# A transformer block on one core: the weights are split inside the first batch's steps, and the bias is read backwards

**Trace summary.** The page is one execution under the profiler, slowest core; times in us unless marked ns, Lnnn a source line. Parts: engine busy times, 40 slices in busy tenths (PEclk is TensorE's granted clock), DMA queues, the critical chain, the costliest instruction groups (busy, mean ns, idle before and its releaser), DMA issues.

```text
span 1919.8 us, 42778 instructions
## 1 busy us (share of the span) xinstructions
PE 1849.5 (96%) x15402; PEld 1723.4 (90%) x15402; DVE 1564.0 (81%) x4704; ACT 1422.7 (74%) x3810; POOL 1006.6 (52%) x1359
## 2 busy tenths in 40 slices
PE   4699999999999999999999999999999999999995
PEld 1499999999999999999999999999999999999994
DVE  3488888888888888888888888888888888888884
ACT  5477777777877777777777777777777777777772
POOL 0255555555555555555555555555555555555553
PEclk9799999999999999999999999999999999999997
DMA  6000000000000000000000000000000000000000
GB/s 217 31 10 5 12 15 15 16 15 7 10 16 15 15 15 13 7 12 15 15 16 15 6 11 16 15 15 15 7 10 15 15 15 15 15 5 11 7 7 12
DMA packets 24886, 34.35 MB, mean 18 GB/s; under 512 B 2449, under 2 KB 17810, under 8 KB 24674
## 3 DMA queue, kind: packets, MB, share of 16 engines
q1 hardware_dynamic: 23906, 28.39, 4.9%
q0 software_dynamic: 768, 3.21, 0.4%
HBM read 23.17 MB, written 8.42 MB: 16 GB/s over the span
## 4 chain that ended last, share of the span: by engine, by line
PE 93%; ACT 2%; DVE 1%; DMA 1%; issue 0%; POOL 0%; SPq 0%; POOLq 0%; DVEq 0%
PE ps L487 52%; PE ps L553 13%; PE ps L532 12%; PE ps L542 11%; PE ps L496 3%; PE ps L504 2%; ACT prob L719 1%; DMA out<-h 0%; DVE prob L841 0%; ACT pT L725 0%; DMA r_rows<-readout_rows 0%; DVE pT L850 0%; ACT L719 0%; DVE normed L811 0%; DVE qk L824 0%
## 5 line engine op out<-in xcount | busy, mean ns | idle before, releaser
L719 ACT ACTIVATE prob<-prob,neg_top 128x255 f32<-128x255 f32 x1024 | 508.2, 500 | 67.2 <-DVE neg_top L841 66.8
L445 POOL TENSOR_TENSOR prob<-prob,inv 128x510 f32<-128x510 f32 x512 | 520.4, 1038 | 65.9 <-DVE inv L855 61.8
L450 POOL CAST oT<-heads 128x256 fp32r<-128x256 f32 x256 | 105.8, 413 | 738.1 <-DVE heads L863 738.1
L487 PE MATMUL ps<-xnT,wqk 128*128 128x256 f32 x3072 | 410.5, 283 | 4.1 <-DVE qk L824 2.3
L850 DVE TENSOR_TENSOR pT<-ps,pT 128x512 fp32r<-128x512 f32 x512 | 352.3, 688 | 60.0 <-ACT pT L725 52.9
L487 PEld LDWEIGHTS ps<-xnT,wqk 128*128 128x128 f32 x3072 | 385.3, 189 | 12.4 <-DVE qk L824 3.0
L841 DVE CUSTOM_DVE_ANT_0 prob<-ps,bias 128x255 f32<-128x255 f32 x1024 | 369.8, 417 | 2.1 <-PE ps L532 2.1
L725 ACT ACTIVATE pT<-ps 128x512 fp32r<-128x512 f32 x512 | 302.9, 592 | 26.6 <-PE ps L542 25.0
L553 PE MATMUL ps<-pT,v 128*128 128x256 f32 x2048 | 294.6, 286 | 1.9 <-DVE pT L850 1.9
L553 PEld LDWEIGHTS ps<-pT,v 128*128 128x128 f32 x2048 | 264.8, 189 | 13.1 <-DVE pT L850 1.4
L542 PE MATMUL ps<-ident,prob 128*128 128x128 f32 x2048 | 265.4, 272 | 0.1
(11 more groups left out here) (93 smaller groups left out, 2491.1 us busy)
## 6 DMA issues: line engine op xcount, KB each, us to landing
xt<-x_cols SPq DMA_DIRECT2D x32, 256.0 KB, 2.7
r_rows<-readout_rows SPq DMA_DIRECT2D x32, 128.0 KB, 3.1
out<-h SPq DMA_DIRECT2D x32, 128.0 KB
out<-h SPq DMA_DIRECT2D x32, 127.0 KB
flipped<-bias_rows POOLq DMA_DIRECT2D x1, 3072.0 KB, 16.5
staged<-w_qk SPq DMA_DIRECT2D x8, 256.0 KB, 5.7
staged<-w_v SPq DMA_DIRECT2D x4, 256.0 KB, 7.7
staged<-w_o SPq DMA_DIRECT2D x4, 256.0 KB, 3.1
```

Of the source, the lines that this page charges most:

```text
L445: pool.tensor_tensor(pr, pr, by, ALU.mult).then_inc(prob_done, 1)
L487: mm = pe.matmul(dst, lhs(a, k), rhs(b, k), start=(start and n == 0), stop=(stop and n == last), skip_group_check=skip)
L719: ex = act.activation(pr, pr, ACT.Exp, bias=neg_top[:, g % 2, hh, t:t + 1], scale=-1.0, accum_out=total[:, g % 2, hh, t:t + 1])
```

**Timings so far.**

| what | value |
|---|---|
| median of 3 runs | 1923.34 us (1923.08 to 1924.71) |
| profiled execution, its own time | 1921.64 us |
| span of the profiled execution | 1919.8 us |
| TensorE busy (matmuls), share of the span | 1849.5 us, 96% |
| VectorE, ScalarE, GpSimd busy | 1564.0, 1422.7, 1006.6 us |
| TensorE's share of the chain that ended last | 93% |
| mean of one biased-score operation on VectorE (line 841) | 417 ns |
| copy of a 128x512 piece to its high half, ScalarE (line 261) | 0.63 us |
| sum of squares of a 128x512 low half, ScalarE (line 256) | 0.64 us, and 0.21 us to read the sum |

**Computes.**

```python
readout, other = x[:, :1], x[:, 1:]                       # 255 tokens a batch
h = gelu(other @ W1 + readout @ W2 + b)
n = layernorm(h)
q, k, v = split_heads(n @ qkv_w.T)                        # 16 heads of 64
scores = q @ k.T * 64 ** -0.5 + bias                      # bias[h, key - query], from 32 buckets
h = h + (softmax(scores) @ v) @ o_w.T
n = layernorm(h)
h = h + (silu(n @ (w_gate/127).T) * (n @ (w_up/127).T)) @ (w_down/127).T
```

**Patch.** The setup block and its closing barrier are gone; its tiles share memory with tiles that are needed only from batch 1 on. The first four weight pieces are split before the first batch's GELU, two more during its layer norm, and the other 21 inside steps 0 to 9. The one-hot table is reversed on the host, the bias table is negated when it is copied, and each pair's window goes from DRAM into the bias tile in its own DMA, with no exchange matmul; VectorE reads it with a stride of -1. The readout term of batch 0 is stored and loaded again on GpSimd's queue. TensorE takes steps 0 to 11 outside the branch and reads the flag behind step 11.

```diff
-    return (bucket[None, :] == np.arange(BUCKETS)[:, None]).astype(np.float32)
+    return (bucket[None, ::-1] == np.arange(BUCKETS)[:, None]).astype(np.float32)
...
-        setup = ExitStack()
-        with setup:
...
-            with nc.Block() as block:
...
-                    pool.dma_start(flipped[:], window).then_inc(flipped_in, 16)
...
-                        pe.matmul(ps[:, 2 + h % 4, 0:WINDOW], exchange[:], flipped[:, h, :],
-                                  start=True, stop=True).then_inc(bias_mm, 1)
...
+        QK_FIRST, V_FIRST, QK_ALL, V_ALL = 4, 6, 10, 12
+        integer_pieces = [n for n, p in enumerate(pieces) if p[3]]
+        PIECES_AT = {0: (6, 7, 8), 1: (9, 10, 11), 2: (12, 13, 14), 3: (15, 16), 4: (17, 18),
+                     5: (19, 20), 6: (21, 22), 7: (23, 24), 8: (25,), 9: (26,)}
...
+        BRANCH_AT = PAIRS + 4
...
             def _(sp):
...
+                def load_piece(n):
+                    if n >= NST:
+                        sp.wait_ge(piece_lo, n - NST + 1)
+                    sp.dma_start(stage(n), pieces[n][0]).then_inc(piece_in[n % NST], 16)
+
+                def load_bias(g):
+                    window = bass.AP(tensor=rel_dram.tensor, offset=2 * g * (REL + 1),
+                                     ap=[[1, P], [REL + 1, 2], [1, WINDOW]])
+                    sp.dma_start(bias[:, 2 * g:2 * g + 2, :], window).then_inc(bias_in[g], 16)
...
-                sp.dma_start(h1[:, 0, :], tok_w[0:P, :]).then_inc(out_free, 16)
-                sp.dma_start(h1[:, 1, :], tok_w[0:P, :]).then_inc(out_free, 16)
...
+                sp.dma_start(w2[:], tok_w[D:2 * D, :].rearrange("(k p) n -> p k n", p=P)).then_inc(r_in, 16)
+                load_x(0)
+                sp.dma_start(w1[:], tok_w[0:D, :].rearrange("(k p) n -> p k n", p=P)).then_inc(w1_in, 16)
+                for n in range(NST):
+                    load_piece(n)
+                sp.wait_ge(rel_stored, 16)
+                load_bias(0)
+                load_x(1)
+                for n in range(NST, len(pieces)):
+                    load_piece(n)
+                    if n == 6:
+                        load_bias(1)
...
             def _(pool):
...
+                pool.wait_ge(r_out, 1)
+                pool.dma_start(r_dram, r_sb[:]).then_inc(r_stored, 16)
+                pool.wait_ge(r_stored, 16)
+                pool.dma_start(r_rows[:], r_dram[0:1, :].broadcast_to([P, D])).then_inc(r_first, 16)
...
             def _(pe):
...
                 queries_keys(0, 0)
-
+                run(partial(step, None), 0, BRANCH_AT)
+
+                pe.wait_ge(lo_reduced, 2)
                 has_lo = pe.value_load(ffn_has_lo[:], min_val=0, max_val=1)
                 with pe.If(has_lo == 1):
-                    run(partial(step, True))
+                    run(partial(step, True), BRANCH_AT)
...
             def _(act):
...
+                    for n in PIECES_AT.get(G - 1, ()):
+                        if n in integer_pieces:
+                            sum_lo(n)
+                    for n in PIECES_AT.get(G, ()):
+                        piece_high(n)
...
             def _(dve):
...
+                def falling(h, first):
+                    at = bias[:, h, first:first + 1]
+                    return bass.AP(tensor=at.tensor, offset=at.offset, ap=[at.ap[0], [-1, S]])
...
                             ins = dve.tensor_tensor_reduce(
                                 prob[:, g % 2, hh, t, 0:S], ps[:, bank_s[hh], t * T:t * T + S],
-                                bias[:, 2 * g + hh, b0:b0 + S], 1.0, HIGHEST, ALU.add, ALU.min,
+                                falling(2 * g + hh, WINDOW - 1 - b0), 1.0, HIGHEST, ALU.add, ALU.min,
                                 neg_top[:, g % 2, hh, t:t + 1])
...
+                    for n in PIECES_AT.get(G, ()):
+                        piece_low(n)
...
+                    if G == BRANCH_AT - 1:
+                        any_low_half()
...
+                dve.wait_ge(r_mm, 1)
+                dve.tensor_copy(r_sb[:], ps[0:B, 1, 0:D]).then_inc(r_out, 1)
+                for n in range(QK_FIRST):
+                    piece_low(n)
                 pre_gelu(0)
```

More of the change, by code:

```diff
@@ L110, in tower_kernel @@
         ps = ctx.enter_context(nc.psum_tensor("ps", [P, 8, 512], F32))
-        setup = ExitStack()
-        with setup:
[L115 to L179, removed]
-            with nc.Block() as block:
[L183 to L219, removed]
-                    pool.dma_start(flipped[:], window).then_inc(flipped_in, 16)
[L221 to L238, removed]
-                        pe.matmul(ps[:, 2 + h % 4, 0:WINDOW], exchange[:], flipped[:, h, :],
-                                  start=True, stop=True).then_inc(bias_mm, 1)
-                    pe.wait_ge(lo_summed, len(integer_pieces))
-                    pe.matmul(ps[0:1, 6, 0:len(integer_pieces)], ones_col[:], lo_sums[:], start=True,
-                              stop=True).then_inc(lo_mm, 1)
-                @block.scalar
-                def _(act):
-                    def sum_lo(n):
-                        _, _, lo, _, ks, w, _ = pieces[n]
-                        j = integer_pieces.index(n)
-                        act.wait_ge(piece_lo, n + 1)
-                        if j > 0:
-                            act.wait_ge(lo_summed, j)
-                        scratch = lo_square[:, 0:ks * w].rearrange("p (k n) -> p k n", k=ks)
-                        act.activation(scratch, lo.bitcast(F32), ACT.Square,
-                                       accum_out=lo_sums[:, j:j + 1]).then_inc(lo_summed, 1)
-                    for n, (_, hi, _, _, _, _, scale) in enumerate(pieces):
-                        act.wait_ge(piece_in[n % NST], 16 * (n // NST + 1))
-                        act.activation(hi, stage(n), ACT.Copy, scale=scale).then_inc(piece_hi, 1)
-                        if n >= len(pieces) - H:
-                            h = n - (len(pieces) - H)
-                            act.wait_ge(bias_mm, h + 1)
-                            act.activation(bias[:, h, :], ps[:, 2 + h % 4, 0:WINDOW], ACT.Copy,
-                                           scale=-1.0).then_inc(bias_out, 1)
-                        if n - 1 in integer_pieces:
-                            sum_lo(n - 1)
-                    sum_lo(len(pieces) - 1)
-                @block.vector
-                def _(dve):
-                    dve.memset(rel_sb[:], 0.0).then_inc(rel_out, 1)
-                    dve.wait_ge(rel_mm, 1)
-                    dve.wait_ge(rel_out, 1)
-                    dve.tensor_copy(rel_sb[:, 0:REL], ps[0:H, 0, 0:REL]).then_inc(rel_out, 1)
-                    dve.wait_ge(r_mm, 1)
-                    dve.tensor_copy(r_sb[:], ps[0:B, 1, 0:D]).then_inc(r_out, 1)
-                    for n, (_, hi, lo, _, _, _, scale) in enumerate(pieces):
-                        dve.wait_ge(piece_hi, n + 1)
-                        if scale == 1.0:
-                            dve.tensor_tensor(lo, stage(n), hi.bitcast(F32), ALU.subtract
-                                              ).then_inc(piece_lo, 1)
-                        else:
-                            dve.scalar_tensor_tensor(lo, stage(n), scale, hi.bitcast(F32), ALU.mult,
-                                                     ALU.subtract).then_inc(piece_lo, 1)
-                    dve.wait_ge(lo_mm, 1)
-                    dve.tensor_reduce(lo_sum[:], ps[0:1, 6, 0:len(integer_pieces)], mybir.AxisListType.X,
-                                      ALU.max).then_inc(lo_reduced, 1)
-                    dve.wait_ge(lo_reduced, 1)
-                    dve.tensor_scalar(ffn_has_lo[:], lo_sum[:], 0.0, None, ALU.is_gt
-                                      ).then_inc(lo_reduced, 1)
@@ L296, in tower_kernel @@
         xt = sb("xt", [P, 3, KD, T])
         r_rows = sb("r_rows", [P, D])
-        h1 = sb("h1", [P, TT, D])
         normed = sb("normed", [P, TT, D])
         xnT = sb("xnT", [P, 2, KD, T], F32R)
-        hnT = sb("hnT", [P, 2, KD, T], F32R)
         qk = sb("qk", [P, 2, 2, 2 * T], F32R)
@@ L309, in tower_kernel @@
         oT = sb("oT", [P, 2, 2, T], F32R)
-        hT = sb("hT", [P, MT, 2, T], F32R)
-        tanh_g = sb("tanh_g", [P, T])
-        gated = sb("gated", [P, 2, T])
         neg_top = sb("neg_top", [P, 2, 2, TT])
@@ L320, in tower_kernel @@
         minus_half = sb("minus_half", [P, TT])
+        NST, CH = 5, 512
+        with ExitStack() as early:
+            w2 = sb("w2", [P, KD, D], F32, early)
+            hot_sb = sb("hot_sb", [BUCKETS, REL], F32, early)
+            rel_sb = sb("rel_sb", [H, REL], F32, early)
+            r_sb = sb("r_sb", [B, D], F32, early)
+            b_row = sb("b_row", [1, D], F32, early)
+            rt = sb("rt", [P, KD, B], F32, early)
+            emb_sb = sb("emb_sb", [BUCKETS, H], F32, early)
+            ones_row = sb("ones_row", [1, B], F32, early)
+            ones_col = sb("ones_col", [P, 1], F32, early)
+            table = sb("table", [1, 2], F32, early)
```

(211 more changed lines are left out.)

**Predicted.** The prediction took TensorE to bound the kernel from step 0 on, behind a serial start. Step 0 41 us earlier, less 9 us in the steps and 3 us at the branch, gave 29 us: 1894 us, range 1884 to 1905.

**Outcome.** The kernel now needs 1.5% less time.

The changed kernel takes 1894.03 us (median of 4 runs, 1892.99 to 1896.2), the kernel before 1923.21 us in the same comparison (4 runs, 1922.26 to 1924.71): a ratio of 0.9849, 95% interval 0.9834 to 0.9864, or 29.2 us less. The profiled executions are 1896.2 us (span 1894.4) and 1921.64 us (span 1919.8), so the two traces stand for 25.4 us of it; the one after is the slowest of its four.

The account below looks back on a forecast made before the run.

Parts of the forecast that it names:

- The direction: Whole kernel: faster by over 0.2% at 0.93, within 0.2% at 0.02, slower at 0.05.
- the place of the gain: The serial start ahead of step 0, where the change acts; from step 0 on TensorE binds.
- the earlier start: Step 0 starts at about 31 us in place of 72.21, 41 us earlier.
- the branch: Behind step 11 TensorE waits for the flag, loads it and branches with nothing else to do: 3 us lost.
- The main cause: Before, the first batch's token sum began at 60.34 us because all weights and the bias came first.
- The serial start: Token sum waits for the readout rows' store and load, landing at 18 us; step 0 follows at about 31.
- The loss in the steps: Splits and square sums make VectorE and ScalarE set about 7.2 us a step: 1 us for each of nine, 9 us.
- The way to the other side: Biased-score operation on VectorE: stride of -1 adds 0.25 us to each of 1024, kernel near 1990 us; slower 0.05.

**Why the prediction was right, with some of its terms mis-sized.**

The forecast was 1894 us; 1894.03 us was measured. The direction, the place of the gain and the order of its parts held. The exact figure is partly luck, since terms that were off cancelled: the earlier start was 1.8 us better than forecast and the splits some 4 us cheaper, the branch 5.7 us dearer, and 1.5 us went to a clock that the forecast left out.

**The main cause holds: the first batch no longer waits for all weights.** Only six of the 27 weight pieces are split (written as a high and a low half) ahead of step 0, the first of the 260 steps that carry pairs of heads through the engines; the other 21 go into steps 0 to 9. In the traces step 0 begins at 29.43 us in place of 72.21, 42.8 us earlier; 41 us were forecast. With the 21 later splits put back ahead of step 0, and all else as changed but the place of the third batch's loads, step 0 comes at 53.33 us and the kernel takes 1914.18 us: 20.2 of the 29.2 us are gone. The bias part (each window loaded straight into the bias tile and read backwards), tried alone on the kernel before, gave 2.0 us. With the 21 splits put back, step 0 still comes 18.9 us earlier than before. That goes with what that run keeps: the first batch's token layer and layer norm beside the weight loads and not behind them, no closing barrier, the bias without exchange matmuls. Of these only the bias was tried alone (4.1 us at step 0).

**The serial start was read rightly.** The forecast was that the first token sum would wait for the readout rows to go to DRAM and back, and that they would land at 18 us. They landed at 17.58 us: the store took 1.73 us and the load 5.74, longer than the 3.15 of the load before. From the token sum to step 0 it took 11.75 us (17.68 to 29.43), as 11.9 had been taken from the trace before.

**The loss in the steps was set too high.** The forecast let VectorE and ScalarE set a pace of 7.2 us a step in place of 6.2 and charged 1 us to each of nine steps, 9 us in all. Measured, the splits cost 4.4 us against the kernel before: 1.1 in step 0 (below) and 3.3 in steps 1 to 10. Against the kernel with no splits in the steps, it is 1.1 and 4.1. The forecast took the sum of added work on the busiest engine for the added time; in fact most of that work went into time in which the engine had been idle. In steps 1 to 10 ScalarE had 12.1 us of idle time before and has 3.9 after. The windows of the changed kernel (stretch, length, busy PE, PEld, DVE, ACT, POOL, then PEclk, DMA share, GB/s):

```profile
39.29:104.24 64.95, 60.60 (x490) 54.42 (x489) 57.95 (x175) 61.05 (x166) 31.07 (x40) 1.00 0.28 85
```

and of the kernel before over the same steps:

```profile
79.44:141.10 61.66, 59.82 (x490) 54.31 (x489) 49.28 (x158) 49.54 (x133) 31.21 (x41) 1.00 0.04 9
```

ScalarE takes on 11.5 us and VectorE 8.7, and the stretch grows by 3.3. The splits were also cheaper there than in the setup: a copy held ScalarE for 0.52 us on average and a square sum for 0.65 (9.44 us for 18 and 7.11 for 11), where the forecast had 0.63 and 0.85.

**The first step lost 2.6 us, and the forecast had only the splits in it.** It takes 9.86 us in place of 7.23. TensorE is busy 7.30 us of it in place of 5.82, and idle 2.56 in place of 1.41. The busy part, 1.5 us, is TensorE's granted clock, a term that the forecast did not have: the first twelve matmuls of step 0 ran at the lower level (1.2 GHz), 2.93 us in place of 1.67, and the mean granted clock of the step was 0.83 in place of 1.00. The idle part, 1.1 us, is the splits: VectorE does three of them ahead of the low half of the values, which TensorE's next matmuls wait for. With none of them in step 0 that wait was 1.41 us, as before, though the step took 9.92 us, since the lower clock lasted longer in it (TensorE busy 8.51 us). With the bias part alone changed, the clock took back 2.2 of the 4.1 us by which step 0 came earlier.

**The branch was set too low.** The forecast had 3 us for the flag, its load and the jump behind step 11, and said that no row priced it. The traces give 8.7 us: steps 11 and 12 take 21.53 us against 12.80 before. Without the load and the jump they take 14.08, so these two cost 7.45 us, and 1.3 us go with the sum of the low halves and the wait for it. By the medians the kernel without them took 1888.24 us, 5.8 us less. So the step of the sum that was mis-sized most is this one: the load and the jump, with nothing else to do meanwhile, alone cost over twice the 3 us. TensorE in the changed kernel over that gap (windows, columns as above), and the instruction fetches in it:

```profile
110.97:117.49 6.52, 0.00 (x0) 0.00 (x0) 2.11 (x7) 1.53 (x6) 3.11 (x4) 0.79 0.03 5
117.49:121.79 4.30, 4.30 (x25) 3.94 (x25) 0.69 (x1) 0.60 (x1) 0.00 (x0) 0.53 0.02 4
```

The flag is ready at 111.78 us (111.64 and 0.14 of VectorE's comparison), and no matmul starts until 117.49; then they run at the lower clock until the clock comes back, 2.93 us for the first twelve in place of 1.65. In that gap the DMA view (110 to 118 us) shows two packets, both on the instruction queue:

```profile
DMA packets 2, 0.03 MB, mean 4 GB/s; under 512 B 0, under 2 KB 0, under 8 KB 0
...
q8 instruction: 2, 0.03, 2.6%
```

The Trainium skill, "Runtime: NRT & Kernel Launch", section "Instruction fetch mechanics", says that a taken branch to a target outside the loaded pages has to fetch it by DMA before execution goes on. The trace agrees: the two fetches lie between the flag and the first matmul. Without the load and the jump the same queue brought one packet between 103 and 118 us, at 107.85, while matmuls ran. Of the two in the gap the first starts at 113.27 us and the second ends at 116.06, so they take 2.8 of the 5.7 us; the flag's load takes 0.49. What fills the 1.0 us ahead of the fetches and the 1.4 us behind them is open.

The same jump stood in the kernel before, ahead of step 0, where TensorE waited for the first queries and keys anyhow: VectorE was done with them at 71.88 us, and step 0 began at 72.21. Put back to that place on a flag set to zero, the jump left 0.6 us to be seen, and the kernel took 1889.66 us.

**The way to the other side did not come.** It was a backward read that slows the biased-score operation. It takes 418 ns against 417.

The forecast's sum was 41 - 9 - 3 = 29 us. As the traces have it: 42.8 - 2.6 - 3.3 - 8.7 = 28.2 us at step 13 (first step, steps 1 to 10, steps 11 and 12). The two profiled executions part by another 2.7 us up to the end. Some 1.6 us of that is the pace of 29 batches: 56.92 us a batch after against 56.87 before. The three runs that start from the changed kernel keep its figure (56.92 to 56.94), and the bias part on the kernel before keeps 56.87, so it is neither the branch, nor the splits in the steps, nor the backward read. Why is open. Another 0.9 us lies in the last batch's feed-forward layer, whose matmuls had the lower clock longer (13.77 us from its first transpose to the start of its last product's final group, 12.86 before). The medians differ by more than the profiled executions do, 29.2 against 25.4 us; no trace of the faster executions shows the rest.

**What to carry to other kernels.**

Where a setup stage loads everything first, look for the smallest set that the first unit of work needs, and let the rest ride inside its steps: the price of work put into engines that are busy four fifths of the time was less than half of its sum here. Look too at what stands behind that work on its engine: three splits held up one low half that TensorE waited for, 1.1 us. Put a jump to far code where its engine has to wait anyhow, and price it by a run, since the profile of a kernel that hides it shows next to nothing. When a wait of TensorE goes away or comes in, ask what its granted clock will be at the next matmul.

**What the runs showed of the hardware.**

- A register load from SBUF and a taken jump cost TensorE 7.45 us in the open by the traces, 5.8 by the medians: no matmul for 5.7 us behind the flag, with two fetches of 16 KB on the instruction queue in 2.8 us of it, then the lower clock. Begun 4.2 us ahead of the end of a wait that was there anyhow (26.1 to 30.28 us), the same pair left 0.6 us.
- The first step was slower behind a shorter setup, in the executions traced. With the 16 matmuls gone that turned the bias round (the text ahead of the prediction has 32: the trace records each as two) and step 0 4.1 us earlier, TensorE began step 0 at a granted clock of 0.50 and took 9.41 us for it; in the kernel before it began at 1.00 and took 7.23. Whether the missing matmuls or the earlier start made the clock come back later, or whether it differs from one execution to the next, is not shown.
- VectorE reads fp32 from SBUF with a stride of -1, beside an operand from PSUM, at the pace of the forward read: 418 ns against 417 for 128x255.
